# The bias of a tile's expert written into PSUM by ScalarE, in a recurrent network with a mixture of experts

### What does this kernel compute?

```python
xW = jnp.einsum('ntd,dh->nth', x, Wx) + b              # 128 x 64 x 256
def step(prev_h, xw_t):
    next_h = jnp.tanh(prev_h @ Wh + xw_t)
    return (next_h, next_h)
_, hs = jax.lax.scan(step, h0, jnp.swapaxes(xW, 0, 1)) # 64 steps
...
logits = jnp.einsum('bsd,ed->bse', x, router_w) + router_b
probs = jax.nn.softmax(logits, axis=-1)
weights = jnp.max(probs, axis=-1)
top1 = jnp.argmax(probs, axis=-1)
y_all = jnp.einsum('bsd,eod->bseo', x, expert_w) + expert_b   # here x is hs
y = jnp.take_along_axis(y_all, top1[:, :, None, None], axis=2)[:, :, 0, :]
out = y * weights[:, :, None]
...
x = x + out
```

### What does the change do?

The expert biases are no longer split into parts and added by a matmul against a matrix of ones. They are loaded whole, spread over all 128 partitions (1 MB instead of 16 KB), in step 8, and ScalarE copies the 256 values of a tile's expert into the tile's bank; the six matmuls of the tile add to that. ScalarE reads the table of experts into registers for this, as TensorE does. The copy waits, as the matmul did, until the bank's former tile has been read. The last warm-up matmul writes to py. The splitting work of ScalarE and VectorE in the first 20 steps, and GpSimd's zeroing of the split biases, are gone.

```diff
-        be_parts = sb("be_parts", [P, E * D], F32R)
+        be = sb("be", [P, E * D])
...
-            sp.dma_start(be2, be).then_inc(be_in, 16)
...
+                if t == 8:
+                    sp.dma_start(be[:, :], be_all).then_inc(be_in, 16)
...
-            pool.memset(done_plus[:, :], (3 * P - 1) / (2.0 * P))
-            pool.memset(be_parts[:, :].bitcast(F32), 0.0).then_inc(consts, 1)
+            pool.memset(done_plus[:, :], (3 * P - 1) / (2.0 * P)).then_inc(consts, 1)
...
-            def bias_high(n):
-                if n == 0:
-                    act.wait_ge(be_in, 16)
-                cols = slice(n * 512, (n + 1) * 512)
-                if n:
-                    act.wait_ge(be_ready, n)
-                nc.scalar.copy(be_hi[:, :], be2[:, cols]).then_inc(be_hi_ready, 1)
-
-            def bias_row(n):
-                cols = slice(n * 512, (n + 1) * 512)
-                act.wait_ge(be_lo_ready, n + 1)
-                nc.scalar.copy(be_parts[0:1, cols], be_hi[0:1, :].bitcast(F32)).then_inc(be_ready, 1)
...
+            def seed_tile(q, at):
+
+                if q == 0:
+                    act.wait_ge(be_in, 16)
+                    act.wait_ge(banks_begun, 1)
+                if made_before[q] is not None:
+                    act.wait_ge(t_o, made_before[q] + 1)
+                elif q:
+
+                    act.wait_ge(lg_ready, T - 1)
+                nc.scalar.copy(made[q][:, 0:D], be[:, bass.ds(at, D)]).then_inc(t_seeded, 1)
...
-            for t in range(LAST):
+            matrix_at = []
+            for t in range(LAST + 1):
...
+                q = TILE_AT.get(t)
+                if q is not None:
+                    seed_tile(q, matrix_at[q - FIRST[ROUND_OF[q]]])
                 q = TILE_AT.get(t + 1)
                 if q is not None:
                     tile_high(q)
...
-                if 2 <= t < 18 and t % 4 == 2:
-                    bias_high((t - 2) // 4)
-                if 4 <= t < 20 and t % 4 == 0:
-                    bias_row((t - 4) // 4)
                 if t == T:
                     exps(CHOOSE[T])
+                if q is not None and q in FIRST:
+                    j = ROUND_OF[q]
+                    act.wait_ge(tab_ready, j + 1)
+                    matrix_at = entries(act, 1, j, 0, FIRST[j + 1] - FIRST[j], (E - 1) * D)
...
-            def bias_low(n):
-                cols = slice(n * 512, (n + 1) * 512)
-                if n == 0:
-                    dve.wait_ge(consts, 1)
-                dve.wait_ge(be_hi_ready, n + 1)
-                V.tensor_tensor(be_parts[0:2, cols], be2[:, cols], be_hi[:, :].bitcast(F32), ALU.subtract).then_inc(be_lo_ready, 1)
...
-                if 3 <= t < 19 and t % 4 == 3:
-                    bias_low((t - 3) // 4)
...
             def product(q, at):
                 qp, a = q % RP, made[q][:, 0:D]
                 cols = bass.ds(at, D)
-                if made_before[q] is not None:
-                    pe.wait_ge(t_o, made_before[q] + 1)
-                elif q:
-
-                    pe.wait_ge(lg_ready, T - 1)
-                mm(a, two_ones[:, :], be_parts[:, cols], start=True)
+                pe.wait_ge(t_seeded, q + 1)
                 pe.wait_ge(t_hi, q + 1)
...
-            for n in range(WARM):
+            for n in range(WARM - 1):
                 mm(prk[:, :], idle[:, 0:P], idle[:, :], start=True, stop=True)
+
+            mm(py[:, :], idle[:, 0:P], idle[:, :], start=True, stop=True).then_inc(banks_begun, 1)
...
                     if q == 0:
                         pe.wait_ge(we_ready, 8)
-                        pe.wait_ge(be_ready, 4)
```

More of the change, by code:

```diff
@@ L97, with rnn_moe_kernel @@
 NA = 3
-def rnn_moe_kernel(nc, xT, x, cT, Wx, WhR, b2, b_all, weT, be, out):
+def rnn_moe_kernel(nc, xT, x, cT, Wx, WhR, b2, b_all, weT, be_all, out):
     ctx = ExitStack()
@@ L191, in rnn_moe_kernel @@
         we = ring[:, 0:KC * E * D].rearrange("p (k m) -> p k m", k=KC)
-        be2 = ring[0:2, KC * E * D:(KC + 1) * E * D]
-        be_hi = sb("be_hi", [2, 512], F32R)
         tile_id = sb("tile_id", [P, NF], U32)
@@ L236, in rnn_moe_kernel @@
         we_ready = sem("we_ready")
-        be_hi_ready = sem("be_hi_ready")
-        be_lo_ready = sem("be_lo_ready")
-        be_ready = sem("be_ready")
+        banks_begun = sem("banks_begun")
         xhi_ready = sem("xhi_ready")
@@ L268, in rnn_moe_kernel @@
         t_lo = sem("t_lo")
+        t_seeded = sem("t_seeded")
         t_y = sem("t_y")
@@ L944, in chunks, with spread @@
         return np.ascontiguousarray(a.reshape(KC, P, -1).transpose(1, 0, 2).reshape(P, -1))
-    def twice(a):
+    def spread(a, n=P):
         a = np.asarray(a).reshape(1, -1)
-        return np.ascontiguousarray(np.broadcast_to(a, (2, a.shape[1])))
+        return np.ascontiguousarray(np.broadcast_to(a, (n, a.shape[1])))
     bias = np.concatenate([np.asarray(L0_cond_b).reshape(-1), np.asarray(L0_ffn_router_b).reshape(-1)])
@@ L958 @@
         "WhR": chunks(np.concatenate([np.asarray(L0_cond_Wh), np.asarray(L0_ffn_router_w).T], axis=1)),
-        "b2": twice(bias),
-        "b_all": np.ascontiguousarray(np.broadcast_to(bias.reshape(1, -1), (P, HW))),
+        "b2": spread(bias, 2),
+        "b_all": spread(bias),
         "weT": chunks(np.asarray(L0_ffn_expert_w).transpose(2, 0, 1).reshape(D, E * D)),
-        "be": twice(np.asarray(L0_ffn_expert_b)),
+        "be_all": spread(np.asarray(L0_ffn_expert_b)),
     }
```

### Where does the old version spend its time?

The page is one execution under the profiler, slowest core; times in us unless marked ns, Lnnn a source line. Parts: engine busy times, 40 slices in busy tenths (PEclk is TensorE's granted clock), DMA queues, the critical chain, the costliest instruction groups (busy, mean ns, idle before and its releaser), DMA issues.

```text
span 236.3 us, 5831 instructions
## 1 busy us (share of the span) xinstructions
PE 211.5 (90%) x1708; PEld 198.2 (84%) x1708; DVE 167.5 (71%) x721; ACT 122.1 (52%) x436; POOL 142.8 (60%) x168
## 2 busy tenths in 40 slices
PE   7799999999999899999999999999995998999400
PEld 3688888878899799999999999999984897899400
DVE  1446787886698678679877886888799856799500
ACT  2377787763756666656656575756451122333100
POOL 8000256335556476767776777777767776777750
PEclk9799999999999999999999999999999579999965
DMA  6999998668997999999899989947987459996210
GB/s 190 400 395 392 349 372 255 230 254 269 367 317 243 330 354 347 285 353 329 332 287 395 309 292 298 371 168 236 358 278 261 172 182 381 375 291 214 89 44 0
DMA packets 31814, 67.13 MB, mean 284 GB/s; under 512 B 4257, under 2 KB 13221, under 8 KB 31654
## 3 DMA queue, kind: packets, MB, share of 16 engines
q1 hardware_dynamic: 22836, 40.65, 52.7%
q0 software_dynamic: 8528, 25.70, 27.4%
q10 hardware_dynamic: 420, 0.40, 0.6%
HBM read 38.89 MB, written 28.77 MB: 286 GB/s over the span
## 4 chain that ended last, share of the span: by engine, by line
PE 81%; DVE 6%; DMA 4%; issue 2%; POOL 2%; ACT 1%; ACTq 0%; DVEq 0%; POOLq 0%
PE acc L760 47%; PE py L760 18%; PE hTp L809 7%; PE tTp L849 5%; DMA whr<-WhR 2%; PE prk L760 2%; POOL out L410 2%; PE hTp L849 2%; DVE hs_lo L697 1%; DVE tile_out L709 1%; DMA out<-tile_out,tile_id 1%; DVE hl L573 1%; ACT hs_hi L505 1%; ACT hh L475 0%; DVE scan L647 0%
## 5 line engine op out<-in xcount | busy, mean ns | idle before, releaser
L400 POOL DMA_INDIRECT sorted_rows<-rows,slot x64 | 67.0, 1046 | 60.7 <-DVE slot L627 43.3
L410 POOL DMA_INDIRECT out<-tile_out,ring x55 | 54.5, 992 | 19.6 <-issue 13.7
L457 ACT ACTIVATE rows<-acc 128x256 f32<-128x256 f32 x64 | 24.5, 383 | 42.5 <-PE acc L760 42.5
L573 DVE TENSOR_TENSOR hl<-hTp,hh 128x128 fp32r<-128x128 f32 x128 | 31.0, 284 | 18.1 <-ACT hh L475 17.5
L760 PE MATMUL acc<-wx_lo,x_hi 128*128 128x256 f32 x124 | 40.2, 324 | 0.0
L709 DVE SCALAR_TENSOR_TENSOR tile_out<-py,ring 128x256 f32<-128x256 f32 x52 | 25.1, 484 | 19.3 <-PE py L760 18.9
L760 PE MATMUL acc<-whr_hi,hh 128*128 128x264 f32 (+1 forms) x128 | 36.6, 306 | 0.1
L475 ACT CAST hh<-hTp 128x128 fp32r<-128x128 f32 x128 | 27.8, 269 | 15.5 <-PE hTp L809 15.3
L760 PE MATMUL acc<-whr_lo,hh 128*128 128x264 f32 (+1 forms) x128 | 33.8, 285 | 0.0
L760 PE MATMUL acc<-wx_hi,x_hi 128*128 128x256 f32 x124 | 32.3, 282 | 0.0
L760 PE MATMUL acc<-whr_hi,hl 128*128 128x264 f32 (+1 forms) x128 | 26.6, 289 | 1.5 <-issue 1.1
(11 more groups left out here) (127 smaller groups left out, 507.3 us busy)
## 6 DMA issues: line engine op xcount, KB each, us to landing
ring<-sorted_rows SPq DMA_DIRECT2D x71, 264.0 KB, 4.8
rows<-x SPq DMA_DIRECT2D x16, 512.0 KB, 8.5
xg<-xT SPq DMA_DIRECT2D x15, 512.0 KB, 5.6
sorted_rows<-filler SPq DMA_DIRECT2D x8, 264.0 KB, 8.2
ring<-weT SPq DMA_DIRECT2D x1, 2048.0 KB, 11.8
sorted_rows<-rows,slot POOLq DMA_INDIRECT x64, 5.0
out<-tile_out,ring POOLq DMA_INDIRECT x55, 3.4
xg<-xT SPq DMA_DIRECT2D x1, 384.0 KB, 6.2
```

The costliest lines, as they stand in the source:

```text
L400: pool.indirect_dma_start(out=srt[:, :], out_offset=bass.IndirectOffsetOnAxis(ap=slot[:, t:t + 1], axis=0), in_=rows[v][:, s, :], in_offse ...
L410: pool.indirect_dma_start(out=out_rows, out_offset=bass.IndirectOffsetOnAxis(ap=index, axis=0), in_=tile_out[q % RO][:, :], in_offset=None ...
L457: nc.scalar.activation(rows[v][:, s, 0:D], acc[t % NA][:, 0:D], ACT.Tanh).then_inc(h_ready, 1)
L573: V.tensor_tensor(hl[:, k, :], hTp[k][:, 0:P], hh[:, k, :].bitcast(F32), ALU.subtract).then_inc(lo_ready, 1)
```

### How fast was the old version?

| | |
|---|---|
| median of three runs | 236.51 us (236.22 to 236.94) |
| the profiled execution: time, span in the trace | 238.0 us, 236.3 us |
| busy: TensorE matmul / weight load | 211.5 us (90%) / 198.2 us (84%) |
| busy: VectorE / ScalarE / GpSimd | 167.5 us (71%) / 122.1 us (52%) / 142.8 us (60%) |
| chain that ended last | PE 81%, DVE 6%, DMA 4%, issue 2%, POOL 2%, ACT 1% |
| mean granted TensorE clock | 0.951 of full |

### Faster or slower?

New time over old: 1.0213, so slower.

| | before | changed |
|---|---|---|
| median | 236.22 us (5 runs) | 241.53 us (5 runs) |
| ratio, 95% interval | | 1.0213 (1.0162 to 1.0264) |
| the same once more, in another set of runs | 235.85 us (7 runs) | 240.48 us (4 runs), 1.0167 (1.0105 to 1.0229) |

The change makes the kernel slower by about 5 us; 235.1 us had been predicted.

A forecast was written before the change was run, and what follows sets the result against it. TensorE issues without a visible gap in the recurrence, but the tanh and GpSimd's queue were to hide most of the 8.4 us saved. Gain 2.4 us, less 1 for GpSimd: 236.5 - 1.4 = 235.1 us, range 232.8 to 236.9.

The forecast's parts named there:

- It just fits: ScalarE in the recurrence: the added copy of about 0.38 us per tile fits the fullest step's 0.42 us idle before the tanh.
- The way it might come out slower: Some 20 steps converting x: copy waiting for the bank delays the tanh 0.15 us; +3 us, 238.1 us; slower 0.14.
- The matmul taken away is worth only 2.4 us in the recurrence: TensorE, 40 tiles in the recurrence: 30 plain steps gain 0.04 us each, 10 with ranks 0.12, sum 2.4 us.
- 0.15 us had been allowed for: Tanh's end to transposes in the recurrence: estimated 0.05 us for the signal and 0.10 us for the weight load.
- GpSimd's queue takes 1 us of the gain: GpSimd, 1.28 us per result scatter, stands close behind in the recurrence; faster tiles lengthen its queue, taking 1 us off 2.4.
- counting nothing there: The 31 tiles after the recurrence: GpSimd's scatters fill that stretch, so faster tiles were counted as no gain.
- The bias work of the first 20 steps and the 1 MB load count as nothing: First 20 steps: bias splitting goes and a 1 MB load comes; both were counted as nothing.

### Why was the prediction wrong?

The main cause: the copy of the bias was put ahead of the next tile's hs_hi in ScalarE's order, and it waits for VectorE to read the former tile out of the bank. (hs_hi is the high part of the next tile; VectorE needs it to work out the low part, hs_lo.) That made VectorE wait for ScalarE, and TensorE for VectorE's tables and for the marks of each token's expert, which it ranks by. With the copy moved behind hs_hi during the recurrence, and all of its work and its wait kept, the kernel took 232.12 us instead of 240.48, beside a kernel before of 235.85. The order alone turned a gain of 3.7 us into a loss of 4.6.

- **"It just fits" (the copy of 0.38 us against 0.42 us of idle time on ScalarE): this step failed.** It priced the copy by its duration. But the copy begins only when VectorE has read the bank: before it ScalarE stood idle for 18.4 us in all on account of that (10.9 of them in the recurrence), and behind it stood an instruction that VectorE waits for. In the kernel before TensorE made this wait, and the trace shows 1.8 us of it. The Trainium skill, "PSUM — Partial Sum Buffer", section "Engine vs sequencer instructions", says that the queues of ScalarE and VectorE are strictly first in, first out. The trace agrees: in one of the steps with a table hs_hi started behind the copy, 1.52 us after the end of ScalarE's work ahead of the copy, though its input was ready.
- **The way it might come out slower (the copy, waiting for the bank, pushes back the tanh in the steps that convert x: 238.1 us): right about the wait, wrong about its path and size.** The path ran by way of hs_hi, VectorE's hs_lo (idle before it 15.7 us instead of 1.2) and TensorE's tables and ranking: a step with a table took 3.28 us instead of 2.86, and the step behind it, which ranks, 3.70 instead of 2.90. Against the same work in the better order it cost 8.4 us, where the sentence had 3; 6.5 us of that lie in ten long steps, the five with a table and the five behind them (34.7 us together against 28.1).
- **The matmul taken away is worth only 2.4 us in the recurrence, since the matmuls of a tile only fill the time of the tanh (0.04 us gained in a plain step), and 1.4 us in all: too small.** With neither matmul nor copy, so that the bias was left out of the result, the kernel took 231.87 us, 4.4 us less than before. In the profiles the steps from 21 to 63 took 114.0 us instead of 117.2, and plain steps fell from 2.74 to 2.63 us, the whole of the matmul. The transposes started 0.05 to 0.13 us after the tanh's end in plain steps of the changed kernel, where 0.15 us had been allowed for.
- **GpSimd's queue takes 1 us of the gain: not seen.** Within the recurrence the gain came through. Behind it the pace of 1.28 us a scatter stayed, and from the last tanh to the end the changed kernel took 61.9 us against 61.4, so that counting nothing there was near (with neither matmul nor copy it was 60.1).
- **The bias work of the first 20 steps and the 1 MB load count as nothing: nearly.** Those steps became 0.5 us faster together.

The two causes inside the loss do not add up. From 231.87 us with neither, the copy without its wait cost 1.9 us, the wait without the copy 4.0, both 8.6. In the ten long steps alone it is the same: 28.0 us with neither, 29.4, 31.7 and 34.7. VectorE's waits for hs_hi nearly do add up (1.2, 7.4, 8.4 and 15.7 us). That each long step had some slack on VectorE, which either of the two used up first, would explain it; it was not measured by itself.

### What carries over to other kernels?

When work moves to another engine, price what it waits for, and look at what stands behind it in that engine's order, not only at its duration and the engine's idle time. An instruction that has to wait for another engine goes behind those that this engine, or the one it waits for, needs next. The best place can differ from stage to stage: behind hs_hi was right in the recurrence, and in the stage of tiles alone it cost 41 us.

### What was not expected of the hardware?

With the copy behind hs_hi also after the recurrence, TensorE waited 0.82 us in each tile of 2.89 us (products at 241.0 us, 243.9 us and so on), and its granted clock stayed at 0.50, the lower level of 1.2 GHz, from the fall behind the end of the recurrence to the end of the kernel. The kernel took 273.96 us. In the kernel with the copy ahead of hs_hi there, the clock fell at the same place, in a stretch of 2 us in which TensorE was busy for 0.80 (172 to 174 us). From 180 to 186 us TensorE was busy throughout at 0.50, and from 186 us on the clock was 1.00:

```profile
180.00:186.00 6.00, 6.00 (x29) 5.94 (x29) 3.65 (x13) 1.69 (x6) 4.46 (x5) 0.50 0.49 166
186.00:202.00 16.00, 14.27 (x111) 12.87 (x110) 12.15 (x31) 9.01 (x28) 11.37 (x12) 1.00 0.98 332
202.00:212.00 10.00, 10.00 (x81) 9.48 (x80) 9.29 (x31) 6.45 (x21) 7.56 (x9) 1.00 0.76 251
```

So the stage lost more than the waits themselves, 24.1 of 41 us: every matmul took longer too, 0.41 us shown for one at the lower clock against 0.28. That the waits kept the clock low fits both traces, but no run here changed the clock alone.
